# Placing each row's end on VectorE and ScalarE by a build-time forecast of landed strips, in a two-layer graph kernel on one core

**Profile.** How to read it: one execution, slowest core, us unless ns; L and a number is a source line. 1 busy time by engine, 2 the same in 40 slices (tenths; PEclk the granted TensorE clock), 3 DMA queues, 4 the chain that set the end, 5 groups by cost and what they waited for, 6 DMA issues and landing times.

```text
span 2418.9 us, 29911 instructions
## 1 busy us (share of the span) xinstructions
PE 2091.8 (86%) x12104; PEld 1640.7 (68%) x12104; DVE 1660.7 (69%) x1260; ACT 689.0 (28%) x1667; POOL 1345.6 (56%) x1437
## 2 busy tenths in 40 slices
PE   2788899999999989999999767787888999977776
PEld 1455567788888867778888655566777777745554
DVE  7776887567776457666765555755567767588787
ACT  2443341533433146112123443511112221200010
POOL 5666656555555256357665252425574756667761
PEclk9999999999999999999999988888999999988898
DMA  9999999989898669689888777658896989899995
GB/s 285 366 372 361 347 358 365 318 303 346 313 316 301 221 175 301 227 312 308 301 287 304 208 235 224 204 178 302 265 265 230 364 320 343 304 364 318 298 262 153
DMA packets 225099, 702.67 MB, mean 290 GB/s; under 512 B 48834, under 2 KB 79554, under 8 KB 224962
## 3 DMA queue, kind: packets, MB, share of 16 engines
q0 software_dynamic: 168192, 664.89, 80.6%
q1 hardware_dynamic: 51776, 34.64, 5.5%
q10 hardware_dynamic: 4994, 1.25, 0.4%
HBM read 698.55 MB, written 2.10 MB: 290 GB/s over the span
## 4 chain that ended last, share of the span: by engine, by line
PE 74%; DVE 17%; issue 3%; ACT 2%; DMA 2%; POOL 1%; SPq 0%; DVEq 0%; ACTq 0%
PE ps_pair L736 52%; PE ps_single L742 15%; DVE ring L621 11%; DMA ring<-in_adj_dram,index 2%; ACT ring L441 1%; PE ps_lin L700 1%; PE ps_lin L684 1%; PE ps_lin L699 1%; POOL ring L392 1%; PE ps_lin L695 1%; PE ps_lin L687 1%; PE ps_lin L690 1%; PE ps_tr L703 1%; ACT sum_s L460 1%; ACT sum_p L462 0%
## 5 line engine op out<-in xcount | busy, mean ns | idle before, releaser
L392 POOL DMA_INDIRECT ring<-in_adj_dram,index x1424 | 1344.1, 944 | 1019.9 <-issue 402.8
L621 DVE STREAM_TRANSPOSE ring<-ring 128x2048 f32<-128x2048 f32 (+7 forms) x742 | 1479.1, 2053 | 158.5 <-ACT ring L441 137.7
L736 PE MATMUL ps_pair<-ring,vec 128*128 128x256 f32 x5760 | 1312.3, 388 | 108.3 <-DVE ring L621 83.3
L736 PEld LDWEIGHTS ps_pair<-ring,vec 128*128 128x128 f32 x5760 | 1107.2, 194 | 300.9 <-issue 110.4
L742 PE MATMUL ps_single<-ring,vec 128*64 128x256 f32 x4864 | 605.6, 402 | 184.2 <-DVE ring L621 177.4
L441 ACT ACTIVATE ring<-ring 128x1024 f32<-128x1024 f32 (+7 forms) x736 | 576.9, 788 | 430.5 <-DMA ring<-in_adj_dram,index 430.1
L742 PEld LDWEIGHTS ps_single<-ring,vec 128*64 128x64 f32 x4864 | 356.4, 144 | 403.2 <-issue 191.6
L460 ACT ACTIVATE sum_s<-ps_single 128x512 f32<-128x512 f32 x76 | 45.2, 594 | 926.3 <-PE ps_pair L736 465.3
L552 DVE TENSOR_TENSOR row_sums<-row_sums,more_sums 128x16 f32<-128x16 f32 x30 | 5.3, 177 | 310.5 <-PE ps_lin L696 166.1
L441 ACT ACTIVATION_READ_ACCUMULATOR ring<-ring 128x1 f32 x736 | 139.6, 190 | 0.0
L556 DVE TENSOR_TENSOR res<-res,ps_lin 128x256 f32<-128x256 f32 x16 | 6.7, 419 | 126.1 <-PE ps_tr L703 116.6
(11 more groups left out here) (79 smaller groups left out, 521.3 us busy)
## 6 DMA issues: line engine op xcount, KB each, us to landing
ring<-in_adj_dram,index POOLq DMA_INDIRECT x1424, 7.1
ring<-in_adj_dram SPq DMA_DIRECT2D x160, 96.0 KB, 2.7
ring<-in_adj_dram SPq DMA_DIRECT2D x160, 64.0 KB
ring<-in_adj_dram SPq DMA_DIRECT2D x160, 32.0 KB
out_dram<-vec SPq DMA_DIRECT2D x64, 32.0 KB
res<-in_x_dram SPq DMA_DIRECT2D x4, 256.0 KB, 7.1
res<-in_x_dram ACTq DMA_DIRECT2D x4, 256.0 KB, 8.2
tmp<-in_L_gnn_weight_dram ACTq DMA_DIRECT2D x2, 64.0 KB
```

What stands on the lines that cost most here:

```text
L392: pool.indirect_dma_start(strip_of(i)[:, g, :], None, adj_q, bass.IndirectOffsetOnAxis(ap=index[:, 0:1], axis=0), element_offset=(QN * (g ...
L621: nc.vector.transpose(blocks, blocks).then_inc(s_turned, 1)
L736: last = nc.tensor.matmul(ps_pair[n % 2][:, cells], vec[:, CB * J + c, :, :], moving, start=(pair == 0), stop=(pair == pairs - 1))
```

**Starting point.**

| what | before |
|---|---|
| time, median of 3 runs | 2422.98 us (2421.77 to 2424.99) |
| profiled execution: time, span | 2420.71 us, 2418.9 us |
| TensorE (PE) busy | 2091.8 us, 86% |
| VectorE (DVE) busy | 1660.7 us, 69% |
| ScalarE (ACT) busy | 689.0 us, 28% |
| GpSimd (POOL) busy | 1345.6 us, 56% |
| transposes of strips (DVE, L621) | 1479.1 us, 742 of them |
| chain that ended last | PE 74%, DVE 17%, issue 3%, ACT 2%, DMA 2% |
| DMA | 702.67 MB, mean 290 GB/s |
| DMA busy share, 0 to 400 us | 1.00, at 344 and 355 GB/s |
| PE busy, 0 to 400 us and 2000 to 2419 us | 304.0 of 400 us, 329.0 of 419 us |
| mean granted TensorE clock | 0.944 of full speed |

**Task.**

```python
def cheb(h, L, weight):            # weight: 4 x 64 x 64
    terms = [h, L @ h]
    for _ in range(2, 4):
        terms.append(2.0 * (L @ terms[-1]) - terms[-2])
    return einsum('kni,kio->no', stack(terms), weight)

def sage(X, adj, W, b):
    deg = clip(sum(adj, axis=1) + 1.0, 1.0)
    z = concat([X, (adj @ X + X) / deg], axis=1) @ W + b
    out = relu(z)
    return out / max(norm(out, axis=1), 1e-12)

h = relu(layernorm(x));  x = x + cheb(h, adj, w_cheb)
h = relu(layernorm(x));  out = x + sage(h, adj, w_sage, b_sage)
```

**Change tried.** A model at build time now follows each strip's load, landing and turning, and each unit of TensorE's work (`turned`, `unit_done`). From it, `end_strip` says behind which strip VectorE does row n's end: the farthest strip whose ring places are free by the row's last unit and which the model has turned by the time that the row is combined, plus 1 us and up to 8 us of what the row has to spare. `sum_strip` says up to which strip ScalarE adds up row sums ahead of its evacuation; it adds up those to `end_strip` behind it, now in all rows. Four buffers hold the row sums of later sweeps in place of two. VectorE does `epilogue` and `epilogue_end` one behind the other; before, `epilogue_end` followed behind the next transpose step.

```diff
--- before.py
+++ after.py
@@ -66,7 +66,10 @@
 PAIRS = GH // 2
 LATENCY = {1: 14.0, 2: 14.0, 3: 20.0, 4: 0.0}
 BLOCK_COST = (0.86, 1.72)
+SUMS = 4
 STORE_LAG = 12
+NARROW_LOAD, LANDING, COMBINE, SLACK, AHEAD = 9.0, 2.0, 4.0, 1.0, 6.0
+CHAIN = {1: 3.0, 2: 3.0, 3: 7.0, 4: 0.0}
 SINGLE, PAIR = 0, 1
 LN_EPS = 1e-5
 L2_EPS = 1e-12
@@ -215,11 +218,10 @@
 
 
 
-    epilogue_at, end_step = [], []
+    epilogue_at = []
     for n in range(len(rows)):
         if n + 1 == len(rows):
             epilogue_at.append(n_units)
-            end_step.append(steps_to[-1])
             continue
         need = first_need.get(n, n_units)
         at = row_start[n + 1]
@@ -227,16 +229,56 @@
                 cost_to[need] - cost_to[at + 1] >= LATENCY[rows[n].sweep]:
             at += 1
         epilogue_at.append(at)
-        ahead = strip_at[at - 1]
-        while ahead < strip_at[at] and free_at[ahead + 1] < at:
-            ahead += 1
-        end_step.append(steps_to[ahead + 1])
 
     def sums_of(n):
         return [i for i in sum_strips if strips[i][0] == n]
 
     sums_to = [sum(steps_of[i] for i in sum_strips[:k]) for k in range(len(sum_strips) + 1)]
     extra_rows = [n for n, r in enumerate(rows) if r.sweep > 1 and sums_of(n)]
+
+    def may_sum(i, n):
+
+        r = strips[i][0]
+        return r not in extra_rows or extra_rows.index(r) < SUMS or extra_rows[extra_rows.index(r) - SUMS] < n
+
+
+    turned, unit_done, queue, turning = [], [], [0.0, 0.0], 0.0
+    for u, (n, i, Js) in enumerate(units):
+        while len(turned) <= i:
+            k = len(turned)
+            w = strips[k][3]
+            freed = unit_done[free_at[k] - 1] if free_at[k] else 0.0
+            queue[narrow[k]] = max(queue[narrow[k]], freed) + (NARROW_LOAD if narrow[k] else GH * max(1.25, 0.165 * w))
+            turning = max(turning, queue[narrow[k]] + LANDING) + 0.15 * steps_of[k] + 1.07 * w
+            turned.append(turning)
+        begin = max(unit_done[-1] if unit_done else 0.0, turned[i])
+        begin += COMBINE * sum(at == u for at in epilogue_at)
+        unit_done.append(begin + cost_to[u + 1] - cost_to[u])
+
+
+
+
+
+    end_strip, sum_strip = [], []
+    for n, at in enumerate(epilogue_at):
+        if n + 1 == len(rows):
+            end_strip.append(len(strips) - 1)
+            sum_strip.append(len(strips))
+            continue
+        need = first_need.get(n, n_units)
+        combined_at = unit_done[at - 1] + COMBINE
+        spare = min(8.0, max(0.0, (unit_done[need - 1] if need > at else combined_at) - combined_at - CHAIN[rows[n].sweep]))
+        ahead = strip_at[at - 1]
+        while ahead + 1 < len(strips) and free_at[ahead + 1] <= row_start[n + 1] and may_sum(ahead + 1, n) and \
+                turned[ahead + 1] <= combined_at + SLACK + spare:
+            ahead += 1
+        end_strip.append(ahead)
+        ahead = first_strip[n + 1]
+        while ahead <= end_strip[n] and turned[ahead] <= unit_done[row_start[n + 1] - 1] + AHEAD and may_sum(ahead, n) and \
+                free_at[ahead] <= row_start[n + 1]:
+            ahead += 1
+        sum_strip.append(ahead)
+    end_step = [steps_to[i + 1] for i in end_strip]
 
     adj_v = adj.rearrange("(a c r) m -> a r c m", a=Q, r=32)
     x_v = x.rearrange("(a c q) f -> a q c f", a=Q, q=32)
@@ -261,7 +303,7 @@
         sum_p = sb("sum_p", [P, BN])
         vec_t = sb("vec_t", [F + 1, BN])
         row_sums = sb("row_sums", [P, NB, G])
-        more_sums = sb("more_sums", [P, 2, G])
+        more_sums = sb("more_sums", [P, SUMS, G])
         rdeg = sb("rdeg", [P, CH])
         ident = sb("ident", [P, P])
         fold = sb("fold", [P, 32])
@@ -431,9 +473,9 @@
                     n, h, J0, w = strips[i]
                     row = rows[n]
                     lo, hi = row.summed(i - first_strip[n])
-                    if row.sweep > 1 and extra_rows.index(n) >= 2:
-                        act.wait_ge(s_degsum, extra_rows.index(n) - 1)
-                    into = row_sums[:, row.C, :] if row.sweep == 1 else more_sums[:, extra_rows.index(n) % 2, :]
+                    if row.sweep > 1 and extra_rows.index(n) >= SUMS:
+                        act.wait_ge(s_degsum, extra_rows.index(n) - SUMS + 1)
+                    into = row_sums[:, row.C, :] if row.sweep == 1 else more_sums[:, extra_rows.index(n) % SUMS, :]
                     for p in range(steps_of[i]):
                         act.wait_ge(*loads_of(i, p))
                         for g in range(GH)[groups_of(i, p)]:
@@ -444,10 +486,7 @@
                     summed[0] += 1
 
             for n, row in enumerate(rows):
-                ahead = first_strip[n + 1]
-                if n + 1 < len(rows) and free_at[ahead] + 2 < row_start[n + 1]:
-                    ahead += 1
-                sum_rows(ahead)
+                sum_rows(sum_strip[n])
                 if n in x_rows:
                     act.wait_ge(s_xt, x_rows.index(n) + 1)
                     if x_rows.index(n):
@@ -461,8 +500,8 @@
                 if row.has_pair:
                     last = nc.scalar.activation(sum_p[:], ps_pair[n % 2][:], ACT.Copy)
                 last.then_inc(s_evac, 1)
+                sum_rows(end_strip[n] + 1)
                 if n in root_rows:
-                    sum_rows(steps_to.index(end_step[n]))
                     roots += 1
                     sl = slice(CB * row.C, CB * row.C + CB)
                     if row.sweep == 3:
@@ -549,7 +588,7 @@
                     dve.wait_ge(s_row, n)
                 if n in extra_rows:
                     dve.wait_ge(s_summed, sums_to[sum_strips.index(sums_of(n)[-1]) + 1])
-                    nc.vector.tensor_tensor(row_sums[:, C, :], row_sums[:, C, :], more_sums[:, extra_rows.index(n) % 2, :],
+                    nc.vector.tensor_tensor(row_sums[:, C, :], row_sums[:, C, :], more_sums[:, extra_rows.index(n) % SUMS, :],
                                             ALU.add).then_inc(s_degsum, 1)
                 if row.sweep == 1:
 
@@ -611,7 +650,7 @@
                     last = nc.vector.tensor_tensor(vec[:, sl, 0, :], tmp[:], res[:, sl, :], ALU.add)
                 last.then_inc(s_row, 1)
 
-            begun = ended = 0
+            finished = 0
             for i, (n, h, J0, w) in enumerate(strips):
                 for p in range(steps_of[i]):
                     dve.wait_ge(*loads_of(i, p))
@@ -620,20 +659,11 @@
                     blocks = strip_of(i)[:, groups_of(i, p), :].rearrange("p g (c q) -> p g c q", q=32)
                     nc.vector.transpose(blocks, blocks).then_inc(s_turned, 1)
                     step = steps_to[i] + p + 1
-                    if ended < begun and step > end_step[ended]:
-                        epilogue_end(ended)
-                        ended += 1
-                    while begun < len(rows) and ended == begun and step >= end_step[begun]:
-                        epilogue(begun)
-                        begun += 1
-                        if begun - 1 not in root_rows:
-                            ended += 1
-            while ended < len(rows):
-                if begun == ended:
-                    epilogue(begun)
-                    begun += 1
-                epilogue_end(ended)
-                ended += 1
+                    while finished < len(rows) and step >= end_step[finished]:
+                        epilogue(finished)
+                        if finished in root_rows:
+                            epilogue_end(finished)
+                        finished += 1
 
         @block.tensor
         def _(pe):
```

**Effect.** The edit saved 5.6% of the run time.

The changed kernel takes 2291.79 us (median of 8 runs, 2282.84 to 2292.95) against 2426.04 us before on the same chip: ratio 0.9443, 95% interval 0.943 to 0.9456. That is 134 us or 5.6% faster. The profiled spans are 2284.1 and 2418.9 us, 134.8 us apart.

What follows compares the result with a forecast made beforehand. It took TensorE to wait largely on VectorE from 1400 to 1800 us, and DMA to bound the first 400 us. Some 28 us back less some 3 us gave 25: 2423 - 25 = 2398 us, range 2362 to 2430.

Steps and rivals of the forecast that it cites:

- Mechanism: At row ends, TensorE idles for VectorE while VectorE stands for TensorE (107.4 us, 1400 to 1800 us); transposes move into that standing.
- the clock: TensorE's granted clock, read as 0.88 to 0.89 from 1400 to 1800 us; no gain was forecast from it.
- the other stretches: Outside 1400 to 1800 us: nothing to speak of was expected back.
- The stretch: From 1400 to 1800 us: TensorE's waits on VectorE, 48.0 us for transposes and 15.5 us for new vectors, together 63.5 us.
- The share given back: Of the 63.5 us, a little under half returns, some 28 us, as not every next strip will have landed.
- The 3 us set aside: Row ends that come later than before cost some 3 us, taken off the gain.
- The DMA bound of the start: In the first 400 us the DMA engines are full, so TensorE's idle time there stays.
- The two parts together: At each row's end, the transpose step between VectorE's two parts is taken out; no size of its own.
- The way to the other side: Row ends one strip too far: vectors 6.76 us late, 34 us less some 14 won, about 2443 us; slower had 0.22.

**Why the prediction had the cause but missed the size.**

**The main cause.** The kernel before put VectorE's part of a row's end 1 or 2 strips into the next rows, so VectorE, which works in order, stood for TensorE's combination (166.1 us in sweep 3) with strips behind it that could have been turned; then TensorE stood for those strips. The forecast puts it 2 to 6 strips into the next rows in most rows of sweep 3. With these places put back and the rest of the change kept (but for ScalarE's sums ahead of its evacuation, which reach only as far as VectorE's place), the kernel took 2436.3 us, 1.0034 of the kernel before; with them, but with two buffers and ScalarE's earlier sums undone, 0.9533. So the places carry the gain: they take the ratio from 0.9997 (VectorE's two parts put together, nothing else) to 0.9533, 0.0464 x 2426 = 113 us; the buffers and ScalarE's earlier sums bring it to 0.9443, 22 us more. Two thirds of the gain need no forecast: with the row ends one strip further than before the ratio was 0.9632.

**Mechanism: right.** The prediction said that TensorE waits for VectorE's transposes while VectorE stands at the row's end, and that the change moves transposes into that standing. In sweep 3 the standing fell from 166.1 to 27.5 us and TensorE's waits for transposes of pair blocks from 68.7 to 4.8 us. What failed is the sum: 25 us forecast, 134 us measured. Two of its terms were too small, the waits counted and the share of them given back, and two were put at nothing, the clock and the other stretches.

**The stretch: too short.** It took 63.5 us of waits for transposes of pair blocks and for new vectors, from 1400 to 1800 us, and said that the other stretches give nothing to speak of. Both kinds ran on over the whole of sweep 3, 1371 to 2129 us: 68.7 + 24.9 = 93.6 us. Transposes ahead of single blocks, which it didn't count, add 22.7 us (17.4 of them from 1400 to 1800 us), 116.3 in all. Cut by the rows' ends and not by round times, sweep 3 saved 114.7 us, sweep 1 14.4 and the last stretch 14.7, and sweep 2 lost 9.0. These are cuts of one trace each: with VectorE's two parts put together alone, where the time stayed the same, the stretches moved by up to 9.3 us. With the forecast's places in sweep 3 alone the kernel took 2327.4 us.

**The share given back: too small.** It allowed a little under half, on the ground that the next strips would often not have landed. In sweep 3 these waits fell from 116.3 to 12.0 us, 90% of them, and TensorE's idle time from 130.8 to 36.2 us, 72% of it. Strips not yet landed did come: VectorE's waits for strips rose from 16.2 to 117.0 us, but it now worked far enough ahead that TensorE hardly waited for it. The 3 us set aside for row ends that come later did not show there: TensorE's waits for new vectors fell from 24.9 to 7.2 us. DMA was not what held sweep 3 before: it moved 310 GB/s over that work in place of 268, once VectorE and TensorE used up strips sooner.

**The clock: left out.** The prediction read a granted clock of 0.88 to 0.89 but gave it no term. Ahead of TensorE's block at 1833.54 us of the kernel before lay 6.66 us of idle time, and the granted clock fell within that gap. Windows of that gap and of 3 us in the resumed work:

```profile
1826.90:1833.50 6.60, 0.00 (x0) 0.00 (x0) 6.57 (x7) 6.57 (x18) 3.81 (x4) 0.75 1.03 364
```

```profile
1833.00:1836.00 3.00, 2.46 (x6) 2.04 (x7) 3.00 (x3) 3.00 (x10) 0.00 (x0) 0.50 0.65 239
```

A clock of 0.50 is the lower of the two levels, 1.2 of 2.4 GHz, and it held on into the next matmuls. The same 48 matmuls, before and after:

```profile
1833.54 12.30 PE L736 MATMUL ps_pair<-ring,vec 128*128 128x256 f32 x48 [6.66 <-DVE ring L621]
```

```profile
1743.63 10.63 PE L766 MATMUL ps_pair<-ring,vec 128*128 128x256 f32 x48
```

So a gap of 6.66 us cost 6.66 + 12.30 - 10.63 = 8.33 us. Over sweep 3 the busy time fell by 20.1 us with the same matmuls, at a mean granted clock of 0.97 in place of 0.91. In windows of 1 us, the busy time times what the granted clock lacked of full speed adds up to 36.6 us before and 17.7 after, so by this estimate 18.9 of the 20.1 us are the clock. The Trainium skill, "TensorE: Matmul & The Clock Gate", section "What's actually happening", has a gate between these two levels that follows how busy TensorE has been; the windows here agree, at 0.50 behind the gap and 1.00 where there was none (1743.6 to 1754.1 us after). 94.6 us of idle time, 20.1 us of busy time (nearly all of it clock) and 20.1 us net from the other stretches make the 134.8 us.

**The DMA bound of the start: wrong.** It held that idle time of the first 400 us stays, since the DMA engines are busy throughout. TensorE's idle time there fell from 96.0 to 84.8 us, and the eighth row ended at 424.9 us before and at 414.0 us after. The windows from 200 to 400 us, before and after:

```profile
200.00:400.00 200.00, 181.22 (x1222) 128.71 (x1219) 156.49 (x85) 75.10 (x141) 123.79 (x133) 0.96 1.00 355
```

```profile
200.00:400.00 200.00, 186.52 (x1235) 134.89 (x1232) 164.29 (x88) 75.20 (x141) 131.60 (x141) 0.98 1.01 373
```

A busy share of 1.00 to 1.01 thus went with rates that differ by 5%. Over all of the first 400 us they differ less, 349 and 355 GB/s, as from 0 to 200 us the changed kernel moved less (338 in place of 344); no run shows why. With the row ends of sweep 1 put back (in one run all row ends, in another all but those of sweep 3), sweep 1 ended 7.2 and 8.0 us later than before in place of 14.4 us earlier, so its gain hangs on them too. With one strip further in place of the forecast it ended 18.0 us earlier.

**The two parts together: counted in, worth nothing by themselves.** The prediction named the transpose between them as time taken out. Alone that measured 0.9997 (0.9984 to 1.001). In its trace TensorE's waits for new vectors in sweep 3 fell from 24.9 to 3.4 us and sweep 3 took 9.3 us less, but the other stretches took 11.0 us more, 7.6 of them behind sweep 3; why is not shown.

**The way to the other side: real, and dearer than priced.** The prediction priced a row end behind a strip that hasn't landed at a transpose of a strip, 6.76 us. With the test for landing taken out the kernel took 2557.1 us, and one such row end had VectorE standing 20.98 us and TensorE 11.22 us, as it began 14.5 us behind its row's combination. Sweep 2, where each row needs the row before it at once, lost 139 us to it, and sweep 3 took 755.8 us, nearly as long as before (757.8). The Trainium skill, "PSUM — Partial Sum Buffer", section "Engine vs sequencer instructions", calls VectorE's queue strictly first in, first out; the trace agrees, as this row's end, whose input was there at 963.9 us, began at 978.4 behind transposes whose first input came at 969.2. The landing test is what kept this away: 0.9443 with it, 1.0532 without.

**The loss in sweep 2.** It is nearly one row end. For the row of block 7 the forecast lets ScalarE sum no strip ahead of its evacuation, where the kernel before let it sum one. VectorE and TensorE then stand, in the changed kernel:

```profile
1029.01 11.02 DVE L660 STREAM_TRANSPOSE ring<-ring 128x2560 f32<-128x2560 f32 x4 [17.15 <-ACT ring L483]
```

```profile
1040.18 16.92 PE L766 MATMUL ps_pair<-ring,vec 128*128 128x256 f32 x64 [9.36 <-DVE ring L660]
```

The next row's end lost 9.6 us there; with VectorE's row ends put back but this forecast kept it lost 9.3 us, and with ScalarE's old rule, and VectorE's row ends as changed, 0.2 us. That rule is no cure for the sweep: two earlier row ends lost 4.9 and 7.1 us in that kernel, and sweep 2 took 13.0 us more than before.

**What to carry to other kernels.**

Where engines that work in order share a pipeline, look at where a short dependent piece stands in an engine's queue: too early, and the engine stands with landed work behind it; too late, and it stands for work in flight with the piece that others need behind it. A blunt step of one strip further gave 0.9632, the forecast 0.9443, and no test of landing 1.0532, so here moving the piece one strip on made two thirds of the gain, and forecasting the landing row by row the rest. For a prediction, cut the trace by sweeps and not by round times, count all waits for the same engine over the sweep, and add what the clock gives back when TensorE's gaps close.

**What the runs showed of the hardware that was not expected.**

- A gap of TensorE cost more than its length: behind the gap of 6.66 us the granted clock stood at 0.50, and 48 matmuls took 12.30 us in place of 10.63. The clock was also 0.50 behind the gap of 5.81 us at 1480 us (and in that gap, which followed others), and 40 matmuls took 11.47 us in place of 8.90.
- A DMA busy share near 1.00 did not fix the rate: 355 GB/s at 1.00 before, 373 GB/s at 1.01 after, from 200 to 400 us (349 and 355 GB/s from 0 to 400 us).
